# Attention elementwise steps on pairs of PSUM banks: one instruction and one wait for 1024 columns instead of 512

## What was changed

The exponential, the high half, the low half and the maximum each work on 1024 columns, that is two banks or two groups, in one instruction. Their semaphores count pairs instead of groups. TensorE waits once for each pair: the main logits of groups 2 and 3 both wait for the exponential of the pair 0 and 1, and those of groups 0 and 1 for the exponential of pair 2 and 3 of the tile before; the same holds for the maximum logits in banks 0 and 1. In ScalarE's order the copy of the maxima now comes behind the exponential of the second pair instead of between two 512-column instructions, and the copy of the transposed output comes behind the first exponential and ahead of the first high half.

```diff
             def low_part(it, ph):
-                for g in range(GROUPS):
-                    pool.wait_ge(phi_ok, GROUPS * (4 * it + ph) + g + 1)
-                    cols = slice(512 * g, 512 * g + 512)
-                    nc.gpsimd.tensor_tensor(p_lo[:, ph % 2, cols], p32[:, g, :], p_hi[:, ph % 2, cols],
-                                            ALU.subtract).then_inc(plo_ok, 1)
+                for pair in range(2):
+                    pool.wait_ge(phi_ok, 2 * (4 * it + ph) + pair + 1)
+                    cols = slice(1024 * pair, 1024 * pair + 1024)
+                    nc.gpsimd.tensor_tensor(p_lo[:, ph % 2, cols],
+                                            p32[:, 2 * pair:2 * pair + 2, :].rearrange("p g n -> p (g n)"),
+                                            p_hi[:, ph % 2, cols], ALU.subtract).then_inc(plo_ok, 1)
...
-            def exps(it, ph, gs):
+            def exps(it, ph, pair):
                 p = 4 * it + ph
-                for g in gs:
-                    act.wait_ge(st_ps, GROUPS * p + g + 1)
-                    if not (isinstance(it, int) and p < 1):
-                        act.wait_ge(plo_ok, GROUPS * (p - 1) + g + 1)
-                    nc.scalar.activation(p32[:, g, :], ps[:, 2 + g % 2, :], ACT.Exp, scale=SM_SCALE
-                                         ).then_inc(exp_ok, 1)
+                act.wait_ge(st_ps, GROUPS * p + 2 * pair + 2)
+                if not (isinstance(it, int) and p < 1):
+                    act.wait_ge(plo_ok, 2 * (p - 1) + pair + 1)
+                nc.scalar.activation(p32[:, 2 * pair:2 * pair + 2, :].rearrange("p g n -> p (g n)"),
+                                     ps[:, 2:4, :].rearrange("p g n -> p (g n)"), ACT.Exp, scale=SM_SCALE
+                                     ).then_inc(exp_ok, 1)
...
-                    nc.scalar.activation(p_hi[:, ph % 2, 512 * g:512 * g + 512], p32[:, g, :], ACT.Copy
-                                         ).then_inc(phi_ok, 1)
+                nc.scalar.activation(p_hi[:, ph % 2, 1024 * pair:1024 * pair + 1024],
+                                     p32[:, 2 * pair:2 * pair + 2, :].rearrange("p g n -> p (g n)"), ACT.Copy
+                                     ).then_inc(phi_ok, 1)
...
                 if l:
                     v_copy(*l)
-                    exps(*l, (0, 1))
-                    high_probs(*l, (0,))
+                    exps(*l, 0)
                 if m:
                     oT_copy(*m)
                 if l:
-                    high_probs(*l, (1,))
-                    exps(*l, (2,))
+                    high_probs(*l, 0)
+                    exps(*l, 1)
                 if not tail:
                     max_copy(it, j)
                 if l:
-                    high_probs(*l, (2,))
-                    exps(*l, (3,))
-                    high_probs(*l, (3,))
+                    high_probs(*l, 1)
...
-            def reduces(it, ph, gs):
+            def reduces(it, ph, pair):
                 p = 4 * it + ph
-                for g in gs:
-                    dve.wait_ge(s_ps, GROUPS * p + g + 1)
-                    V.tensor_reduce(nmax[:, ph % 2, HG * g:HG * g + HG],
-                                    ps[:, g % 2, :].rearrange("p (h k) -> p h k", k=SEQ), AX.X, ALU.max,
-                                    negate=True).then_inc(s_red, 1)
+                dve.wait_ge(s_ps, GROUPS * p + 2 * pair + 2)
+                V.tensor_reduce(nmax[:, ph % 2, 2 * HG * pair:2 * HG * pair + 2 * HG],
+                                ps[:, 0:2, :].rearrange("p g (h k) -> p (g h) k", k=SEQ), AX.X, ALU.max,
+                                negate=True).then_inc(s_red, 1)
...
@@ max_logits
+                if not (isinstance(it, int) and p == 0 and gs[0] == 0):
+                    pe.wait_ge(s_red, 2 * p + gs[0] // 2)
                 for g in gs:
-                    if not (isinstance(it, int) and GROUPS * p + g < 2):
-                        pe.wait_ge(s_red, GROUPS * p + g - 1)
@@ logits
                 for g in gs:
-                    if not (isinstance(it, int) and GROUPS * p + g < 2):
-                        pe.wait_ge(exp_ok, GROUPS * p + g - 1)
+                    if g % 2 == 0 and not (isinstance(it, int) and p == 0 and g == 0):
+                        pe.wait_ge(exp_ok, 2 * p + g // 2)
@@ attend
-                pe.wait_ge(plo_ok, GROUPS * p + 2 * half + 2)
+                pe.wait_ge(plo_ok, 2 * p + half + 1)
```

More of the change, by code:

```diff
@@ L412, in low_part @@
             def low_part(it, ph):
-                for g in range(GROUPS):
-                    pool.wait_ge(phi_ok, GROUPS * (4 * it + ph) + g + 1)
-                    cols = slice(512 * g, 512 * g + 512)
-                    nc.gpsimd.tensor_tensor(p_lo[:, ph % 2, cols], p32[:, g, :], p_hi[:, ph % 2, cols],
-                                            ALU.subtract).then_inc(plo_ok, 1)
+                for pair in range(2):
[4 more added lines that the diff above has]
+                                            p_hi[:, ph % 2, cols], ALU.subtract).then_inc(plo_ok, 1)
             low_part(0, 0)
             low_part(0, 1)
-            pool.wait_ge(plo_ok, 2 * GROUPS)
+            pool.wait_ge(plo_ok, 4)
             max_of_weights(0, 2)
@@ L519, in weight_round, with high_probs @@
                                      bias=rnd[:, 1:2]).then_inc(wu_ok, 1)
-            def exps(it, ph, gs):
+            def exps(it, ph, pair):
                 p = 4 * it + ph
-                for g in gs:
-                    act.wait_ge(st_ps, GROUPS * p + g + 1)
-                    if not (isinstance(it, int) and p < 1):
-                        act.wait_ge(plo_ok, GROUPS * (p - 1) + g + 1)
-                    nc.scalar.activation(p32[:, g, :], ps[:, 2 + g % 2, :], ACT.Exp, scale=SM_SCALE
-                                         ).then_inc(exp_ok, 1)
-            def high_probs(it, ph, gs):
-                p = 4 * it + ph
-                for g in gs:
[L535 to L539, removed]
-                    nc.scalar.activation(p_hi[:, ph % 2, 512 * g:512 * g + 512], p32[:, g, :], ACT.Copy
-                                         ).then_inc(phi_ok, 1)
+                act.wait_ge(st_ps, GROUPS * p + 2 * pair + 2)
[4 more added lines that the diff above has]
+                                     ).then_inc(exp_ok, 1)
+            def high_probs(it, ph, pair):
+                p = 4 * it + ph
+                act.wait_ge(exp_ok, 2 * p + pair + 1)
+                if isinstance(it, int) and p == 0 and pair == 0:
+                    act.wait_ge(scr_ok[2], STORES)
+                if not (isinstance(it, int) and p < 2) and pair == 0:
+                    act.wait_ge(av_ps, 2 * (p - 1))
+                nc.scalar.activation(p_hi[:, ph % 2, 1024 * pair:1024 * pair + 1024],
+                                     p32[:, 2 * pair:2 * pair + 2, :].rearrange("p g n -> p (g n)"), ACT.Copy
+                                     ).then_inc(phi_ok, 1)
             def v_copy(it, j):
@@ L839, in step @@
                 if not tail:
-                    reduces(it, j, (0, 1))
+                    reduces(it, j, 0)
                 if (l := lagged(it, j, 4)):
@@ L843, in step @@
                 if not tail:
-                    reduces(it, j, (2, 3))
+                    reduces(it, j, 1)
                 if isinstance(it, int) and it == 0:
@@ L1044, in max_transpose @@
                 p = 4 * it + ph
-                pe.wait_ge(s_red, GROUPS * (p + 1))
+                pe.wait_ge(s_red, 2 * (p + 1))
                 if not (isinstance(it, int) and p < 3):
```

## The computation

```python
q = apply_axial_rope((layernorm(x) @ Wq).reshape(b, n, 32, 8), pos)
k, v = split(ctx @ Wkv);  k = apply_axial_rope(k, pos)
logits = einsum('bqhd,bkhd->bhqk', q, k) * scale
w = softmax(logits)
attn = einsum('bhqk,bkhd->bqhd', w, v).reshape(b, n, 256)
x = x + attn @ Wout + bout
x = x + ffn(layernorm(x))      # 4-bit fake quantisation of activations and weights
```

## Where the time went without the edit

| what | value |
|---|---|
| median of 3 runs | 267.34 us (265.74 to 272.18) |
| the profiled execution | 263.43 us, span 261.6 us |
| PE busy | 207.8 us (79%) |
| DVE busy | 169.3 us (65%) |
| ACT busy | 165.1 us (63%) |
| POOL busy | 129.9 us (50%) |
| PE busy in 130 to 200 us | 10.00 of each 10 us, granted clock 1.00 |
| ACT busy in the same stretches | 8.20 to 9.07 of each 10 us |
| exponential, line 528 | 64 x, mean 587 ns |
| high half, line 540 | 64 x, mean 623 ns |
| low half, line 417 | 64 x, mean 1173 ns |
| maximum, line 798 | 64 x, mean 686 ns |

### Profiler output for the unedited kernel

The page is one execution under the profiler, slowest core; times in us unless marked ns, Lnnn a source line. Parts: engine busy times, 40 slices in busy tenths (PEclk is TensorE's granted clock), DMA queues, the critical chain, the costliest instruction groups (busy, mean ns, idle before and its releaser), DMA issues.

```text
span 261.6 us, 5473 instructions
## 1 busy us (share of the span) xinstructions
PE 207.8 (79%) x1792; PEld 107.7 (41%) x1792; DVE 169.3 (65%) x374; ACT 165.1 (63%) x310; POOL 129.9 (50%) x115
## 2 busy tenths in 40 slices
PE   0539775996447469509999999999999888799994
PEld 0135342652111224204555455545455445365552
DVE  3996719989870354445766766776677898747232
ACT  0146605694486346804888899888888944977740
POOL 6653028999923333044566666555555994100000
PEclk9968797999555755957999999999999997999999
DMA  7980002455793730410142323232400000011213
GB/s 148 329 302 0 0 0 86 156 185 153 234 357 105 247 94 25 126 56 0 40 125 81 113 76 113 75 117 80 119 4 1 4 0 3 0 40 44 80 51 111
DMA packets 39465, 25.38 MB, mean 97 GB/s; under 512 B 6270, under 2 KB 38936, under 8 KB 39448
## 3 DMA queue, kind: packets, MB, share of 16 engines
q1 hardware_dynamic: 39124, 24.94, 30.9%
q10 hardware_dynamic: 324, 0.22, 0.4%
HBM read 16.63 MB, written 8.39 MB: 96 GB/s over the span
## 4 chain that ended last, share of the span: by engine, by line
PE 54%; DVE 13%; issue 8%; POOL 8%; SPq 6%; ACT 5%; DMA 4%; ACTq 0%; POOLq 0%; DVEq 0%
PE ps L1032 11%; PE ps L1061 7%; PE ps L1084 6%; PE ps L1017 6%; PE ps L1039 6%; PE ps L1156 5%; POOL rot_or_w L379 5%; PE ps L1144 5%; DVE prod_or_out L753 3%; DMA mgrp<-mrow 2%; DVE hl_or_h L768 2%; PE ps L1075 2%; SPq L273 2%; ACT trig_or_ffn L495 1%; SPq L282 1%
## 5 line engine op out<-in xcount | busy, mean ns | idle before, releaser
L417 POOL TENSOR_TENSOR proj_or_probs<-ctx_or_p,proj_or_probs 128x512 f16<-128x512 f32 x64 | 73.2, 1173 | 59.5 <-ACT proj_or_probs L540 52.7
L798 DVE TENSOR_REDUCE nmax<-ps 128x8 f32<-128x512 f32 x64 | 41.2, 686 | 26.8 <-PE ps L1017 26.5
L528 ACT ACTIVATE ctx_or_p<-ps 128x512 f32<-128x512 f32 x64 | 35.9, 587 | 31.9 <-PE ps L1039 31.6
L540 ACT ACTIVATE proj_or_probs<-ctx_or_p 128x512 f16<-128x512 f32 x64 | 39.7, 623 | 0.9
L1061 PE MATMUL ps<-xln_or_v,proj_or_probs 128*128 128x36 f16 x768 | 25.0, 180 | 10.4 <-POOL proj_or_probs L417 10.4
L1061 PEld LDWEIGHTS ps<-xln_or_v,proj_or_probs 128*128 128x128 f16 x768 | 22.9, 97 | 14.8 <-POOL proj_or_probs L417 10.8
L1039 PE MATMUL ps<-mgrp,ones 1*64 1x512 f16 x128 | 21.1, 437 | 9.3 <-DMA mgrp<-mrow 9.3
L1017 PE MATMUL ps<-qk,qst 128*64 128x512 f16 x128 | 23.8, 451 | 5.9 <-DVE nmax L798 3.0
L379 POOL TENSOR_TENSOR rot_or_w<-prod_or_out 128x512 f32<-128x512 f32 x16 | 24.0, 1516 | 8.7 <-issue 7.1
L1032 PE MATMUL ps<-qk,kst 128*64 128x512 f16 x128 | 27.7, 430 | 0.7 <-ACT ctx_or_p L528 0.7
L1032 PE MATMUL ps<-qk,ksw 128*64 128x512 f16 x128 | 27.0, 419 | 0.0
(11 more groups left out here) (132 smaller groups left out, 350.1 us busy)
## 6 DMA issues: line engine op xcount, KB each, us to landing
qk<-qk_scr SPq DMA_DIRECT2D x128, 32.0 KB, 1.8
qk_scr<-hl_or_h SPq DMA_DIRECT2D x4, 512.0 KB, 3.5
qst<-qk_scr SPq DMA_DIRECT2D x8, 256.0 KB, 2.9
kst<-qk_scr SPq DMA_DIRECT2D x8, 256.0 KB, 2.9
ksw<-ksw_scr SPq DMA_DIRECT2D x8, 256.0 KB, 3.3
out_y<-prod_or_out SPq DMA_DIRECT2D x8, 256.0 KB, 2.1
x_sb<-in_x SPq DMA_DIRECT2D x1, 1536.0 KB, 10.0
w2f<-in_w SPq DMA_DIRECT2D x1, 1024.0 KB, 10.6
```

The lines of the kernel that those rows point to most:

```text
L417: nc.gpsimd.tensor_tensor(p_lo[:, ph % 2, cols], p32[:, g, :], p_hi[:, ph % 2, cols], ALU.subtract).then_inc(plo_ok, 1)
L528: nc.scalar.activation(p32[:, g, :], ps[:, 2 + g % 2, :], ACT.Exp, scale=SM_SCALE).then_inc(exp_ok, 1)
L540: nc.scalar.activation(p_hi[:, ph % 2, 512 * g:512 * g + 512], p32[:, g, :], ACT.Copy).then_inc(phi_ok, 1)
L798: V.tensor_reduce(nmax[:, ph % 2, HG * g:HG * g + HG], ps[:, g % 2, :].rearrange("p (h k) -> p h k", k=SEQ), AX.X, ALU.max, negate=True).t ...
```

## Measured

New time over old: 1.0178, so slower.

| | before | after |
|---|---|---|
| median | 267.06 us (264.19 to 272.18, 10 runs) | 273.37 us (269.57 to 278.76, 10 runs) |
| ratio to the kernel before | | 1.0178 (95% interval 1.0114 to 1.0242) |
| span of the profiled execution | 261.6 us | 269.2 us |
| first exponential to the end of the span | 181.94 us | 186.29 us |
| settled step (11 steps, mean) | 7.22 us | 7.52 us |

The ratio compares fast runs with fast runs, while the medians include slow ones, of which the kernel after had more, so the medians lie further apart than the ratio says. The change costs 1.8%, by the ratio 4.8 us (0.0178 x 267.06). The two traces differ by 7.6 us in span, but 3.25 us of that lie before the first exponential (79.66 us before, 82.91 us after), in a part that the change doesn't touch; in the six traces of the experiments this start came at 80.69 to 83.00 us.

What follows compares the result with a forecast made beforehand. The prediction took TensorE to bound the attention at 7.23 us a settled step. The exponential stall of 4.2 to 5.6 us and 0.5 us for GpSimd made about +5 us, near 272.3 us, range 267.5 to 277.5.

Steps and rivals of the forecast that it cites:

- TensorE sets the pace, so saved instruction overheads buy nothing: Attention, settled steps: TensorE busy without a gap, 7.23 us a step; fixed cost saved on ScalarE, VectorE, GpSimd gains nothing directly.
- TensorE newly waits 0.35 to 0.4 us in every step for the exponential of the pair: Attention, main logits of group 2: TensorE stands still until the first pair's exponential ends; 4.2 to 5.6 us over all steps.
- the later start: First pair's exponential in each step: starts only when the second bank is filled, about 0.2 us later, at 164.8.
- the number of steps: Attention: the stall for the pair's exponential was counted over 12 to 14 steps.
- The low halves come later but just fit: GpSimd ahead of attend: first pair ends near 169.55, wanted at 169.25 plus the new stall; nothing added in settled steps.
- Half a microsecond where GpSimd is already last, early in the attention: Early attention, places where GpSimd is already last: later low halves add 0.5 us.
- The clock stays at full speed: Clock: should stay at full speed, with no time added to the forecast.

## Looking back

### Why the prediction came true, and which of its terms were off

**The main cause.** TensorE sets the pace of the attention, and its main logits (the transposed logits of which ScalarE takes the exponential) use two PSUM banks in turn. With one exponential over both banks, TensorE may refill the first bank only when both have been read. The settled step went from 7.22 to 7.52 us, and with the exponential alone made on two banks (and the copy of the maxima moved behind it, as in the change), all else as before, it took 7.53 us and the whole kernel 1.7% more (interval 0.9% to 2.5%), against 1.8% for the whole change. In that kernel TensorE stood still for 0.2 to 0.3 us ahead of the main logits of the third group, until the exponential was done, in each of ten steps (2.3 us in all). The time from the attend block ahead of these logits (TensorE's product with v) to the logits themselves was 0.69 us before and 0.99 us after the change, as means over the settled steps: the 0.30 us by which a step grew.

- **"TensorE sets the pace, so saved instruction overheads buy nothing": right.** The trace shows 10.6 us less busy time on ScalarE and GpSimd together and the same on VectorE, and a slower kernel. With the maxima alone paired, which takes 2 us off them (41.2 to 39.2 us) and gives TensorE no wait in the settled steps, a step took the same 7.22 us. The Trainium skill, page "Perfetto Trace Analysis", section "Optimizing Scalar/DVE Operations", says that grouping helps if the engine is saturated, and that breaking instructions up may help where an engine that isn't saturated causes gaps on another. The trace agrees: before the change ScalarE was busy for 61.53 of 70 us between 130 and 200 us and TensorE for all 70, and grouping opened gaps on TensorE, which was then busy for 67.89.
- **"TensorE newly waits 0.35 to 0.4 us in every step for the exponential of the pair": the mechanism right, the size a little too large.** Measured is 0.30 us per step. The 1024-column exponential took 1.023 us, as forecast (1.0), but it hardly began later: over the eleven settled steps it started 0.52 us behind the start of the matmuls that complete its logits (line 1036, formerly 1039), against 0.48 us before, so 0.04 us later on average and not 0.2. So it was over about 0.1 us sooner than forecast. The settled steps were also 11, not 12 to 14. Together that makes 3.3 us, where the prediction had 4.2 to 5.6 us. The mis-sized terms are the later start and the number of steps.
- **"The low halves come later but just fit": right.** The low halves are GpSimd's subtractions, which attend needs before it can start. In the changed kernel they ended 0.3 us before TensorE took them, and no settled step waited for them. The runs showed how narrow that was: with high and low halves alone paired, where the step isn't stretched by the exponential, TensorE waited for them in every settled step and a step took 7.34 us, the kernel 0.5% more (interval 0.04% to 1.0%). The changed kernel with the exponential alone put back only came down to 7.39 us, 0.8% over the kernel before (0.3% to 1.3%); of the 0.17 us that its step lies above 7.22 us, the halves alone account for 0.12 us, and the last 0.05 us are open. The two costs don't add up: the wait for the exponential puts off attend too, and gives the low halves the time that they lack. Of 0.31 us (exponential alone) and 0.12 us (halves alone) the changed kernel shows 0.30 us, the larger one.
- **"Half a microsecond where GpSimd is already last, early in the attention": not borne out, and too small to be read.** From the first exponential to that of the fourth tile the time grew by only 0.2 us (41.64 to 41.83 us), although a wait of TensorE for GpSimd of 8.7 us (7.8 us after) lies there. From the exponential of the fifteenth tile to the end of the kernel it grew by 0.82 us (60.89 to 61.71 us). Neither difference can be put down to the change from one trace each: in four kernels with only a part of the change the first stretch took 40.78 to 43.95 us and the last 60.67 to 63.79 us. The low halves did cost more wait at the end, as the second half of the fifteenth tile's attend waited 1.18 us for them, 0.68 us before; whether any of the 0.82 us comes from that wasn't tested by a run.
- **"The clock stays at full speed": right where it was meant.** From 130 to 200 us it was granted at 1.00 before and after, which is the 2.4 GHz level, so the short waits didn't cost the clock. Behind the settled steps it did fall, in both kernels: 0.66 from 215 to 220 us and 1.00 from 220 to 230 us before, 0.76 and 0.78 after. The kernel with the maxima alone paired had 0.50 and 0.91 there, and the changed kernel with the exponential put back 1.00 in both, so this doesn't follow the change either.

The parts together: 0.19 us up to the settled steps, 3.34 us in them, 0.82 us behind them, 4.35 us in all from the first exponential on; the ratio says 4.8 us with an interval of 3.0 to 6.5 us. The 3.34 us are the part whose cause the runs show, and they lie in that interval by themselves; where the rest up to 4.8 us comes from, if it is there at all, is open. That the forecast of +5 us came so close to 4.8 us is therefore partly luck: its largest term was 4.2 to 5.6 us, and 3.3 us were found.

The cause was also tried the other way round. With other matmuls of 0.55 us moved between the two blocks of main logits, the changed kernel no longer waited for its exponentials and its settled step was the same as that of the kernel before with the same move, 7.35 us both. That move costs 0.13 us per step and a slow start by itself, so it gains nothing as a version, and it would hide the 0.12 us of the low halves.

### What to carry to other kernels

An instruction over two buffers that another engine fills in turn turns double buffering into single buffering: before you widen it, lay its end beside the next use of the first buffer, and count the gap against the other work that the filling engine has in between. The gain is overhead on engines that may be waiting anyway; the price falls on the engine that sets the pace. And where two such limits lie close together, taking one away gives back only the distance to the next one.

### What was new about the hardware

- One exponential over 1024 PSUM columns took 1.023 us, two back to back over 512 took 1.08 to 1.09 us together, since their records overlap by about 0.1 us (0.59 us each alone). So a pair saves only 0.06 us where the singles already stand back to back. The Trainium skill, page "ScalarE: Activation LUTs", section "What ACT_TABLE_LOAD costs", gives 186 ns plus 0.833 ns per column for an instruction with immediate scale and bias, and an overlap of about 93 ns for neighbours. That comes to an estimate of 1.04 us for one and 1.13 us for two. The trace has 1.023 and 1.08 to 1.09 us, near both.
- GpSimd's subtraction had little to save: 2.13 us for 1024 columns against 2.25 to 2.27 us for two of 512.
- The part ahead of the attention, the same code in all kernels, ended anywhere between 79.66 and 83.00 us in eight traces. With the maxima alone paired, the stretch from there to the fourth tile's exponential took 43.69 us instead of 41.64 us, while a settled step took the same 7.22 us. A difference of a few microseconds between two spans has to be located before it is explained.
